# A graph layer's edge sort: keys taken as they come, instead of pre-sorted in groups of four

### Which function is being tuned?

```python
def _L0_gnn_ref(x, weight_relation, root, edge_index, edge_type, edge_norm, dim):
    h = jnp.einsum('nd,rdo->rno', x, weight_relation)
    src = edge_index[1]
    dst = edge_index[0]
    msg = h[edge_type, src]
    msg = msg * edge_norm[:, None]
    out = jax.ops.segment_sum(msg, dst, num_segments=dim)
    out = out + x @ root
    return out
edge_index = jnp.stack([src, dst])
h = jnp.maximum(_layernorm(x, axis=-1), 0.0)
x = x + _L0_gnn_ref(h, L0_gnn_weight_relation, L0_gnn_root, edge_index, edge_type_32, edge_weight, 3125)
```

### What was edited?

The network of three steps that sorts each group of four edges (VectorE, 21 operations of 104x256) is left out, and the transposes read the keys and weights directly. `windows()` takes the spread of 416 independent draws instead of that of 104 sorted groups of four. `place` shares the memory of `swap`.

```diff
@@ -48,7 +48,6 @@
 SLOTS = 512
 IN_ROWS = COLS * P // SLOTS
 FULL_IN_ROWS, TAIL_EDGES = EDGES // SLOTS, EDGES % SLOTS
-FOUR, PART = 4, P // 4
 BLK = IN_ROWS
 assert IN_ROWS * SLOTS == COLS * P and IN_ROWS - FULL_IN_ROWS == 1
 
@@ -96,18 +95,10 @@
 
 
 
-    n = COLS // FOUR
-    k = np.arange(n + 1)
-    ways = np.array([math.lgamma(n + 1) - math.lgamma(i + 1) - math.lgamma(n - i + 1) for i in k])
+    k = np.arange(COLS + 1)
+    ways = np.array([math.lgamma(COLS + 1) - math.lgamma(i + 1) - math.lgamma(COLS - i + 1) for i in k])
     shares = np.arange(1, 4096) / 4096
-    at_most = []
-    for q in shares:
-        chances = np.ones(1)
-        for rank in range(FOUR):
-            p = sum(math.comb(FOUR, i) * q ** i * (1 - q) ** (FOUR - i) for i in range(rank + 1, FOUR + 1))
-            chances = np.convolve(chances, np.exp(ways + k * math.log(p) + (n - k) * math.log(max(1 - p, 1e-300))))
-        at_most.append(np.cumsum(chances))
-    at_most = np.array(at_most)
+    at_most = np.array([np.cumsum(np.exp(ways + k * math.log(q) + (COLS - k) * math.log(1 - q))) for q in shares])
     top = [float(shares[np.argmax(at_most[:, c] <= MISS)]) if at_most[-1, c] <= MISS else 1.0
            for c in range(COLS)]
     seam = SEG_TYPES / RELS
@@ -186,7 +177,7 @@
         ring_idx = sb("ring_idx", [P, RING], U32)
         src_abs = sb("src_abs", [P, COLS])
         seg_s = sb("seg_s", [P, COLS])
-        place = sb("place", [P, COLS])
+        place = swap[:, :, :].rearrange("p a c -> p (a c)")[:, 0:COLS].bitcast(F32)
         turned = sb("turned", [P, COLS])
         tmp_i = sb("tmp_i", [P, COLS], I32)
         limit = sb("limit", [P, 2, COLS])
@@ -224,8 +215,6 @@
         e_seg, e_turn, e_place = (e_all[0:IN_ROWS, (1 + i) * SLOTS:(2 + i) * SLOTS] for i in range(3))
         e_hi = e_stage[:, 3 * SLOTS:4 * SLOTS]
         e_low = e_stage[:, 4 * SLOTS:5 * SLOTS]
-        four_key = e_stage[:, 5 * SLOTS:8 * SLOTS].bitcast(F32)
-        half_w, four_w = e_all[0:IN_ROWS, SLOTS:2 * SLOTS], e_all[0:IN_ROWS, 2 * SLOTS:4 * SLOTS]
         root_raw = e_all[:, 4 * SLOTS:4 * SLOTS + FEAT]
 
         psum = ctx.enter_context(nc.psum_tensor("psum", [P, 8, 512], F32))
@@ -241,7 +230,6 @@
         w_in = [sem(f"w_in{q}") for q in range(len(STEPS))]
         root_in = sem("root_in")
         key_step = sem("key_step")
-        four_step = sem("four_step")
         edges_t = sem("edges_t")
         sort_in = sem("sort_in")
         sort_step = sem("sort_step")
@@ -285,7 +273,7 @@
 
         CHECKED = 5
         NSTEP = int(math.log2(SLOTS)) * (int(math.log2(SLOTS)) + 1) // 2
-        SORT_OPS, FOUR_OPS = 6, 7
+        SORT_OPS = 6
         MEAN_STEPS = int(math.log2(FEAT)) + 1
 
         block = ctx.enter_context(nc.Block())
@@ -558,10 +546,11 @@
                                                edges[:, b * P:(b + 1) * P], ident[0:IN_ROWS, 0:IN_ROWS])
                 last.then_inc(edges_t, 1)
 
-            pe.wait_ge(four_step, 3 * FOUR_OPS - 2)
-            to_partitions(6, four_key)
-            pe.wait_ge(four_step, 3 * FOUR_OPS)
-            to_partitions(7, four_w)
+            pe.wait_ge(key_step, 10)
+            to_partitions(6, e_hi.bitcast(F32))
+            pe.wait_ge(weights_in, 32)
+            pe.wait_ge(pads_ready, 3)
+            to_partitions(7, e_w)
             for c in range(-(-GROUPS // 4)):
                 if c >= 4:
                     pe.wait_ge(hT_hi_ready, c - 3)
@@ -701,45 +690,6 @@
             dve.wait_ge(key_step, 9)
             nc.vector.tensor_tensor(e_hi[:], e_hi[:], e_low[:], ALU.bitwise_or).then_inc(key_step, 1)
 
-
-            dve.wait_ge(key_step, 10)
-            dve.wait_ge(weights_in, 32)
-            in_key, in_w = e_hi.bitcast(F32), e_w
-
-            def outer_inner(v, c):
-                v = v[:, 0:SLOTS].rearrange("p (i u c) -> p i u c", u=4, c=c)
-                return v[:, :, 0:4:3, :], v[:, :, 1:3, :]
-
-            def in_two(v, c):
-                v = v[:, 0:SLOTS].rearrange("p (i j h c) -> p i j h c", i=2, h=2, c=c)
-                return v[:, :, :, 0, :], v[:, :, :, 1, :]
-
-            def exchanged(v):
-                lower = v[:, 0:18 * PART].rearrange("p (i u c) -> p i u c", u=9, c=PART)
-                upper = v[:, PART:15 * PART].rearrange("p (i u c) -> p i u c", u=7, c=PART)
-                return lower[:, :, 0:7:2, :], upper[:, :, 0:7:2, :]
-
-            steps = (
-
-                (outer_inner(in_key, PART), outer_inner(four_key, PART), outer_inner(in_w, PART), outer_inner(half_w, PART)),
-
-                (in_two(four_key, 2 * PART), outer_inner(in_key, 2 * PART), in_two(half_w, 2 * PART), outer_inner(in_w, 2 * PART)),
-
-                (in_two(in_key, PART), exchanged(four_key), in_two(in_w, PART), exchanged(four_w)))
-            for i, ((ka, kb), (na, nb), (wa, wb), (va, vb)) in enumerate(steps):
-                did = FOUR_OPS * i
-                sw = swap[0:IN_ROWS, i % 2, :].rearrange("p (i u c) -> p i u c", i=ka.shape[1], c=ka.shape[3])
-                if i:
-                    dve.wait_ge(four_step, did)
-                nc.vector.tensor_tensor(sw, ka, kb, ALU.is_gt).then_inc(four_step, 1)
-                nc.vector.tensor_copy(va, wa).then_inc(four_step, 1)
-                nc.vector.tensor_copy(vb, wb).then_inc(four_step, 1)
-                nc.vector.tensor_tensor(na, ka, kb, ALU.min).then_inc(four_step, 1)
-                nc.vector.tensor_tensor(nb, ka, kb, ALU.max).then_inc(four_step, 1)
-                dve.wait_ge(four_step, did + 2)
-                nc.vector.copy_predicated(va, sw, wb).then_inc(four_step, 1)
-                dve.wait_ge(four_step, did + 3)
-                nc.vector.copy_predicated(vb, sw, wa).then_inc(four_step, 1)
 
             dve.wait_ge(const_ready, 4)
             dve.wait_ge(edges_t, 1)
```

### What did one profiled run look like?

The page is one execution under the profiler, slowest core; times in us unless marked ns, Lnnn a source line. Parts: engine busy times, 40 slices in busy tenths (PEclk is TensorE's granted clock), DMA queues, the critical chain, the costliest instruction groups (busy, mean ns, idle before and its releaser), DMA issues. The chain is left out here.

```text
span 736.6 us, 9284 instructions
## 1 busy us (share of the span) xinstructions
PE 590.0 (80%) x2901; PEld 493.4 (67%) x2901; DVE 458.1 (62%) x1119; ACT 444.0 (60%) x877; POOL 493.4 (67%) x484
## 2 busy tenths in 40 slices
PE   0003896969989979999999999997877687799685
PEld 0001585748868868888888899995666565688563
DVE  0089999972324445677676778876556556445543
ACT  0036694837757634787776788976565555554543
POOL 2076960037777778777787777777777776777772
PEclk9999999879999999999999999999999999757855
DMA  1150296857878755311111111112112112112121
GB/s 46 58 170 1 115 377 246 302 222 281 328 268 321 262 179 183 113 48 45 46 44 47 49 52 49 42 47 64 52 51 65 51 50 62 53 51 65 51 64 40
DMA packets 42201, 85.79 MB, mean 116 GB/s; under 512 B 8847, under 2 KB 19325, under 8 KB 42146
## 3 DMA queue, kind: packets, MB, share of 16 engines
q1 hardware_dynamic: 28434, 57.14, 20.5%
q0 software_dynamic: 13312, 27.29, 13.9%
q10 hardware_dynamic: 400, 0.71, 0.3%
HBM read 32.30 MB, written 52.80 MB: 116 GB/s over the span
## 5 line engine op out<-in xcount | busy, mean ns | idle before, releaser
L402 POOL DMA_INDIRECT ring<-table,ring_idx x416 | 434.0, 1043 | 134.6 <-issue 117.0
L832 DVE SCALAR_TENSOR_TENSOR m_lo<-ring,wgt,m_hi 128x128 fp32r<-128x128 f32 x416 | 137.9, 348 | 203.2 <-ACT m_hi L506 202.9
L617 PE MATMUL psum<-sel,m_hi 128*128 128x512 f32 (+40 forms) x866 | 217.1, 353 | 54.3 <-DVE m_lo L832 53.6
L837 DVE TENSOR_SCALAR sel<-iota,src_abs 128x858 fp32r<-128x858 f32 (+48 forms) x326 | 222.7, 683 | 22.2 <-PE psum L617 17.5
L617 PE MATMUL psum<-sel,m_lo 128*128 128x512 f32 (+40 forms) x866 | 210.3, 345 | 0.0
L617 PEld LDWEIGHTS psum<-sel,m_hi 128*128 128x128 f32 x866 | 143.0, 202 | 94.3 <-DVE m_lo L832 77.5
L506 ACT ACTIVATE m_hi<-ring,wgt 128x128 fp32r<-128x128 f32 x416 | 140.9, 389 | 99.3 <-DMA ring<-table,ring_idx 98.8
L494 ACT ACTIVATE stage<-psum 128x512 f32<-128x512 f32 x200 | 117.0, 599 | 85.8 <-PE psum L589 53.2
L617 PEld LDWEIGHTS psum<-sel,m_lo 128*128 128x128 f32 x866 | 145.0, 204 | 14.1
L517 ACT ACTIVATE stage<-iota,src_abs 128x850 f32<-128x850 f32 (+41 forms) x90 | 89.5, 995 | 39.8 <-PE psum L617 39.6
L587 PE MATMUL psum<-w_hi,hT_hi 128*128 128x512 f32 x200 | 82.9, 414 | 13.9 <-ACT stage L494 13.0
(11 more groups left out here) (95 smaller groups left out, 303.6 us busy)
## 6 DMA issues: line engine op xcount, KB each, us to landing
table<-stage SPq DMA_DIRECT2D x72, 512.0 KB
table<-stage SPq DMA_DIRECT2D x48, 256.0 KB
ring<-table,ring_idx POOLq DMA_INDIRECT x416, 2.7
x_sb<-in_x SPq DMA_DIRECT2D x3, 512.0 KB, 20.8
ring<-in_L_gnn_weight_relation SPq DMA_DIRECT2D x3, 512.0 KB, 5.8
out<-x_sb SPq DMA_DIRECT2D x6, 256.0 KB
table<-stage SPq DMA_DIRECT2D x3, 212.0 KB
ring<-in_L_gnn_weight_relation SPq DMA_DIRECT2D x2, 256.0 KB, 5.5
```

The lines of the kernel that those rows point to most:

```text
L402: nc.gpsimd.indirect_dma_start(out=rows[:, s, :], out_offset=None, in_=from_rows, in_offset=bass.IndirectOffsetOnAxis(ap=ring_idx[:, s:s + ...
L617: last = nc.tensor.matmul(acc[:, a:e], part[:, c % MRING, :], chosen[:, a - lo:e - lo], start=False, stop=False, skip_group_check=True)
L832: nc.vector.scalar_tensor_tensor(m_lo[:, u % MRING, :], ring[:, bass.ds((slot + u) * FEAT, FEAT)], wgt[:, bass.ds(t + u, 1)], m_hi[:, u % ...
L837: return nc.vector.tensor_scalar(sel[:, slot, 0:hi - lo], iota[:, lo:hi], src_abs[:, bass.ds(c, 1)], None, ALU.is_equal)
```

### How long did it take before?

| what | before |
|---|---|
| time, median of 3 runs | 742.58 us (739.95 to 744.68) |
| span of the profiled execution | 736.6 us |
| TensorE matmul busy | 590.0 us (80%) |
| TensorE weight load busy | 493.4 us (67%) |
| GpSimd busy | 493.4 us (67%) |
| VectorE busy | 458.1 us (62%) |
| ScalarE busy | 444.0 us (60%) |
| the gathers, 416 operations | 434.0 us busy |
| chain that ended last | GpSimd gathers 19%, issue 11%, gather transfers 10% of the span |

### What happened to the run time?

Slower: a run takes 2.6% more time than it did.

| what | before | after |
|---|---|---|
| time, median | 741.27 us (737.08 to 744.68, 4 runs) | 760.35 us (759.02 to 761.41, 4 runs) |
| ratio | | 1.0265, 95% interval 1.0218 to 1.0311 |
| span of the profiled execution | 736.6 us | 759.6 us |
| gathers, 416 operations | 434.0 us, 1043 ns each | 459.1 us, 1104 ns each |
| VectorE selections, 326 operations | 222.7 us, 683 ns each | 254.9 us, 782 ns each |

The kernel is slower by 19 us in the median. The page of the kernel after: the engines' busy time, and the groups of instructions of the gathers and of VectorE's selections (busy us, mean ns of one, idle before it and what ended that).

A forecast was written before the change was run, and what follows sets the result against it. The prediction took GpSimd's gathers to set the end, with TensorE catching up about when they end. From 742.6 us it took off 3 for the front and added 15 for slower gathers: 755 us, range 736 to 785 us.

The forecast's parts named there:

- What sets the end: the gathers: GpSimd, one gather per column at a 1.37 us pitch; TensorE catches up and waits by 550 to 600 us.
- The front: 21 VectorE operations leave 46 to 57.5 us, some 11 us; about 3 us gained, as the sort waits for the deviation.
- The width: Middle windows grow from 858 to about 1165 nodes, those near 1322 by some 25%; 0.18 us more a column on VectorE.
- TensorE: a quarter to a third more work, and it catches up in time: Products on TensorE: lag stays inside the ring of 104, slack after 500 us lets it catch up about when gathers end.
- The gathers' price: GpSimd's gathers, slowed by a busier VectorE: 0.05 us more on some 300 columns, 15 us.
- two stretches of 50 us: GpSimd ran 35 operations where VectorE was busy 36.65 us, 39 where 29.72; so a busier VectorE seems to slow gathers.
- the sum: Whole kernel: 742.6 us, less 3 at the front, plus 15 at the gathers, is 755 us.

### Why was the prediction right, with one term too small?

The prediction was slower, from 742.6 to 755 us with a range of 736 to 785; the kernel went from 741.27 to 760.35 us, 19 us more where 12 were forecast. The main cause of the measured outcome: the selections that VectorE builds grew with the windows, from 683 to 782 ns each, and gathers on GpSimd, which set the end of the kernel, are held at two stages of their course until such a selection is over, so the 416 gathers took 25.1 us more (1104 for 1043 ns each). With only VectorE's selections made wide, on a kernel without the pre-sort and with narrow windows, the time went from 736.93 to 757.2 us; with only TensorE's products and ScalarE's selections made wide it came to 740.5 us.

- **What sets the end: the gathers.** This held. The first gather started 3.2 us earlier (155.81 for 159.03 us), the last 23.0 us later (747.22 for 724.23), and the span grew by 23.0 us. Before and after, only five of the 416 waited for more than 0.5 us.
- **The front: 11 us of pre-sort removed, 3 us gained.** This held, and for the reason given: the sort's fourth step waits for ScalarE's deviation. The keys came to the sort 10.0 us earlier, but the deviation ended at 61.70 us, where it had ended at 62.00, and so the reciprocal that the layer norm needs came only 3.4 us earlier, after a wait of 2.10 us. The steps ahead of that wait were themselves slower, which the wait hid: two of their operations took 1.60 and 2.77 us where their like take 0.4 to 0.6, each beside an operation of GpSimd of 1.39 or 2.51 us that ended just ahead of it. The pre-sort had taken such holds itself: two of its operations took 1.38 and 1.64 us. The prediction had not seen that; it changed nothing of the gain. With the narrow windows kept, leaving out the pre-sort was worth 1.5 us in the medians (ratio 0.9979, 0.9956 to 1.0002), so the 3 us stand in the traces only.
- **The width.** Predicted from the binomial spreads: 858 to about 1165 nodes in the middle, some 25% more near 1322. The windows came out at 1152 in the middle, and the widest went from 1352 to 1692. The price of a node was taken as 0.58 ns; by the means it is (782 - 683) / (1038.5 - 845.6) = 0.51 ns. The middle's 307 nodes were used for all columns, where the mean grew by 193, so VectorE's added time was put at 0.18 us a selection and was 0.10.
- **TensorE: a quarter to a third more work, and it catches up in time.** This held in its consequence. The summed windows grew by 23%, a little less. TensorE was full until about 640 us where it had been full until about 500, and the idle time before the gathers grew by no more than 1.3 us. Even the kernel that had all its products wide and the selections of VectorE narrow ran in 740.5 us.
- **The gathers' price: 0.05 us on some 300 columns, 15 us.** This term was mis-sized: it measured 0.060 us on all 416, 25.1 us. The 0.05 us was taken and not worked out, so that it came near is in part luck: by the prediction's own figures VectorE would have had some 40 us more on these columns (300 x 3/4 x 0.18), a price of 0.37 us for each us, where it had 32.2 us more in all (254.9 for 222.7) at 0.78. A time put too long and a price put too low made up for each other in part. That work on VectorE slows the gathers is what the runs show, but VectorE's busy share, from which the rate had been guessed in two stretches of 50 us, is a poor measure of it. From 300 to 350 us VectorE was busy for 34.39 us after and 36.65 before, and GpSimd still ran 30 operations for 35, since each selection was longer. The better measure is the selections' own time: by the run with only VectorE's selections wide it is 23.3 us of gathers for 31.6 us of selections, 0.74 us a us on the mean. The 10 us that the sum lacked are those of the first segment: the 106 gathers begun before 300 us, left out of the sum, took 2.1 us more, and the next 50, where windows are widest, 8.1 us more, 0.16 us each and not 0.05. The other 260 took 14.9 us more, 0.057 each, which is near the price taken. These lengths are of one trace of each kernel.

The terms measured, -3.2 + 25.1 + 1.3 us of gaps, make 23.2 us, for 23.0 between the two traces. The medians differ by 19.1; the profiled execution of the kernel before, at 736.6 us, was a short one, and that of the kernel after the longest of its four.

The Trainium skill, in SBUF — State Buffer, section "🔬 SBUF: two separate sides", says that GpSimd, which writes the descriptors of a DMA issued from its queue, is locked out of a pair of ports that the two share while VectorE runs an operation in a two-port mode. With that the traces agree: gathers that overlap a selection took 1.063 us before and 1.141 after on the mean, all others 0.955 and 0.946. The Trainium skill, in VectorE: DVE Perf Modes, section "Mode 2×_2P — use both read ports for one tensor", names tensor_scalar and tensor_copy, which have no second tensor, as the operations that can run in such a mode, with two results a cycle. Here a tensor_scalar selection 1152 nodes wide took 887 ns, 1.3 nodes a ns, and a scalar_tensor_tensor selection 1190 wide 1.45 us, 0.8 a ns. The rows show the holds and their sizes; that it is the ports which hold was not isolated.

### What carries over to other kernels?

When gathers from GpSimd set the pace, long VectorE operations beside them have a price of their own even though VectorE is far from full (62% busy here): each us that was added to the selections cost 0.74 us of gathers. That is the price of what was added, as a mean: it was 1.5 us in the first 156 columns and 0.25 in the rest, and all the selections before, 222.7 us, went with only some 40 us of longer gathers. What counts is when a selection begins and ends beside a gather of 0.94 us: one that began ahead of the gather holds it from the start, one that began in its first 0.48 us only if it lasts past 0.85. So a price has to be read for the stage at hand. A pre-sort that costs 11 us once but narrows 416 windows by a fifth is then cheap, and most of those 11 us were hidden behind a later wait anyhow. Look for the engine whose operations follow each other without a wait from the first to the last, then for what stretches them, before counting the work of the engine that is busiest.

### What did the runs show of the hardware that was not expected?

- A gather of GpSimd that meets a tensor_scalar selection of VectorE is held in two ways: nearly all of the long ones, 157 of 172 before and 204 of 216 after, end 0.12 us or 0.81 us after the end of a selection. An undisturbed one takes 0.94 to 0.95 us. The hold that ends 0.81 us before the gather's end is called early here, the other late.
- A selection with two tensor inputs holds the gathers as well, and more, as it is longer. With the selections written as scalar_tensor_tensor in the kernel before, they took 1096 ns for 683, the gathers 1217 ns for 1043, and the time rose from 740.11 to 812.58 us; single gathers lasted 5.4 to 5.9 us across three or four selections in a row, where gathers that met no selection took 0.947 us on the mean. With the same edit in the kernel after, one gather took 12.7 us. That this form would leave the gathers alone had been one of two expectations. It does so for the late hold alone: no gather ended 0.12 us after a selection of this form, and 192 of 215 long ones ended 0.81 us after one.
- It goes the other way too. In the front of the kernel after, a sort operation of VectorE with two tensor inputs started at 51.53 us and took 1.60 us beside a tensor_tensor of GpSimd (51.50 us, 1.39 us long), and a predicated copy from 56.66 us took 2.77 us beside another (56.43 us, 2.51 us long). Elsewhere in the same steps they take some 0.4 and 0.6 us. Here it cost no time, as the next step still waited 2.10 us for ScalarE.
- TensorE's share of the busy time says little here: 628.4 us of 741.4 (85%) with wide products, for 583.2 us of 732.0 (80%) with narrow ones, and 3.6 us between their medians.
